# Output products, bias, residual and store of a graph layer moved into the edge loop, with six edge slots and four gather slots

**Profile.** One profiled execution on the slowest core, in us unless ns is written; L12 is line 12 of the kernel. 1 busy time (PEld: TensorE's weight loads), 2 busy tenths in 40 slices (PEclk: granted clock), 3 DMA queues, 4 the chain that ended last, 5 costly groups with the idle time before them and its releaser, 6 DMA issues.

```text
span 681.0 us, 22507 instructions
## 1 busy us (share of the span) xinstructions
PE 603.6 (89%) x7838; PEld 548.6 (81%) x7838; DVE 394.8 (58%) x1484; ACT 310.9 (46%) x444; POOL 460.0 (68%) x473
## 2 busy tenths in 40 slices
PE   0674999999999999999989999999999998989996
PEld 0233898898888888889889888888888987888896
DVE  8855536636656466565564665646646556366346
ACT  2992534535345444454453544535445444344300
POOL 7303777777777777777777777777777777777500
PEclk9986579999999999999999999999999999899999
DMA  9247556656656666666665665566656656556654
GB/s 246 53 139 248 145 148 176 176 155 175 178 159 170 166 176 177 157 178 161 172 176 157 177 175 161 168 162 176 179 157 174 163 171 176 140 173 176 169 135 134
DMA packets 81662, 113.26 MB, mean 166 GB/s; under 512 B 23607, under 2 KB 53407, under 8 KB 81547
## 3 DMA queue, kind: packets, MB, share of 16 engines
q1 hardware_dynamic: 59173, 65.85, 32.7%
q0 software_dynamic: 21904, 44.88, 25.5%
q10 hardware_dynamic: 470, 1.06, 0.6%
HBM read 103.75 MB, written 8.00 MB: 164 GB/s over the span
## 4 chain that ended last, share of the span: by engine, by line
POOL 56%; issue 19%; PE 13%; ACT 5%; DMA 4%; DVE 2%; DVEq 1%; POOLq 0%; SPq 0%; ACTq 0%
POOL gathered L452 56%; PE apply_ps L1014 4%; ACT h L494 2%; PE win_ps L981 2%; DMA gathered<-h_table,gather_idx 2%; PE count_ps L1071 2%; PE count_ps L1072 2%; DMA h<-x 1%; PE count_ps L999 1%; ACT parts L497 1%; PE win_ps L987 1%; PE count_ps L861 1%; DMA h_table<-parts 1%; ACT counts L550 1%; ACT parts L478 0%
## 5 line engine op out<-in xcount | busy, mean ns | idle before, releaser
L452 POOL DMA_INDIRECT gathered<-h_table,gather_idx x455 | 440.0, 967 | 168.6 <-issue 166.5
L550 ACT CAST counts<-count_ps 128x600 f32 (+1 forms) x325 | 231.1, 711 | 319.8 <-PE count_ps L999 307.0
L1014 PE MATMUL apply_ps<-counts,parts 128*128 128x140 bf16 (+1 forms) x3822 | 293.9, 216 | 16.1 <-DVE acc L761 6.4
L1014 PEld LDWEIGHTS apply_ps<-counts,parts 128*128 128x128 bf16 x3822 | 246.5, 100 | 43.0 <-issue 15.5
L981 PE MATMUL win_ps<-hot,edge_rows 128*128 128x64 f32 x1560 | 256.2, 281 | 7.7 <-DMA edge_rows<-edge_attr 7.7
L981 PEld LDWEIGHTS win_ps<-hot,edge_rows 128*128 128x128 f32 x1560 | 219.7, 198 | 11.0 <-issue 7.9
L776 DVE TENSOR_TENSOR counts<-counts,count_ps 128x50 f32 x299 | 112.3, 376 | 185.1 <-ACT counts L550 168.0
L999 PE MATMUL count_ps<-hot_code,hot_lo 128*128 128x325 bf16 x650 | 148.8, 311 | 16.9 <-DVE counts L776 14.6
L743 DVE TENSOR_SCALAR hot_code<-iota_h,code_t 128x650 bf16<-128x650 f16 x325 | 132.7, 408 | 0.1
L742 DVE TENSOR_SCALAR hot_lo<-iota_h,lo_t 128x128 bf16<-128x128 f16 x325 | 87.8, 270 | 3.0 <-PE count_ps L999 3.0
L987 PE MATMUL win_ps<-hot,gathered 128*128 128x64 bf16 x1365 | 78.5, 194 | 3.4 <-DMA gathered<-h_table,gather_idx 3.3
(11 more groups left out here) (104 smaller groups left out, 204.5 us busy)
## 6 DMA issues: line engine op xcount, KB each, us to landing
edge_rows<-edge_attr SPq DMA_DIRECT2D x156, 320.0 KB
gathered<-h_table,gather_idx POOLq DMA_INDIRECT x455
h_table<-parts SPq DMA_DIRECT2D x5, 768.0 KB
out<-h SPq DMA_DIRECT2D x12, 256.0 KB
h<-x SPq DMA_DIRECT2D x5, 512.0 KB, 9.8
edge_rows<-x SPq DMA_DIRECT2D x1, 768.0 KB, 5.4
h_table<-parts SPq DMA_DIRECT2D x1, 576.0 KB
edge_rows<-x SPq DMA_DIRECT2D x1, 512.0 KB
```

What stands on the lines that cost most here:

```text
L452: pool.indirect_dma_start(gathered[:, slot, j, :], None, h_dram, bass.IndirectOffsetOnAxis(ap=gather_idx[:, g, j:j + 1], axis=0)).then_inc ...
L550: act.copy(o.rearrange("p (a q) w -> p a q w", a=2), count_ps[:, 2 * (k % 2):2 * (k % 2) + 2, 0:HALF].rearrange("p a (q w) -> p a q w", w= ...
L1014: last = pe.matmul(apply_ps[:, 0:n], parts[:, m // PARTS, m % PARTS, :], counts[:, i % 2, m // PARTS, 0:n], start=m == 0, stop=m == NT * P ...
```

**Starting point.**

| what | value |
|---|---|
| time, median of 3 runs | 684.33 us (683.28 to 685.27) |
| profiled execution, time | 682.84 us |
| profiled execution, span | 681.0 us |
| PE busy | 603.6 us (89%) |
| PEld busy | 548.6 us (81%) |
| DVE busy | 394.8 us (58%) |
| ACT busy | 310.9 us (46%) |
| POOL busy | 460.0 us (68%) |
| mean granted TensorE clock | 0.966 |

**Reference program.**

```python
h = relu(layernorm(x))                             # 6250 x 128
agg_src  = segment_sum(h[src], dst, 6250)          # 6250 x 128
agg_edge = segment_sum(edge_attr_128, dst, 6250)   # 6250 x 128
out = x + relu(concatenate([h, agg_src, agg_edge], 1) @ W.T + b)
```

**Modification.** The whole output of a group of four tiles is made in the loop, two steps after the last step that adds to it, for 11 of the 13 groups (44 of 49 tiles). TensorE turns the three bf16 parts with a negated identity (12 bf16 matmuls in place of 4 fp32 transposes), and for each tile sums three fp32 products in PSUM (own term and both aggregates) in place of one in the loop and two behind it. VectorE does two operations per group in the loop (bias add into `acc`, then relu with residual) in place of one; x is read back into `h` in four loads inside the loop, and the groups are stored from there. Two groups (5 tiles) are left for the end. The number of slots for edge rows goes from five to six, that for gathered rows from five to four. A small check on the data is added at the start.

```diff
-ESLOTS = 5
-GSLOTS = 5
+ESLOTS = 6
+GSLOTS = 4
...
+STEP_NODES = SPS * SUB * N // E
+LAST_STEP = [-(-(t1 * P + EARLY_NODES) // STEP_NODES) - 1 for t0, t1 in GROUPS]
+FINISHED_IN = [i + 2 for i in LAST_STEP if i + 2 < STEPS]
+LATE = len(FINISHED_IN)
...
 # SyncE, in the loop over sub-blocks
+                    if n % SPS == 3:
+                        i = n // SPS
+                        if 1 <= i <= len(XCH):
+                            load_x(i - 1)
+                        if i - 2 in FINISHED_IN:
+                            store(FINISHED_IN.index(i - 2))
...
 # ScalarE
+            def copy_turned(g):
+                act.wait_ge(turned, g + 1)
+                w = (GROUPS[g][1] - GROUPS[g][0]) * F
+                act.activation(staged_tiles(g), turn_bank(g)[:, 0:w].rearrange("p (t f) -> p t f", f=F), ACT.Copy, scale=-1.0
+                               ).then_inc(turn_copied, 1)
...
 # VectorE
-            def own_term(i):
-                dve.wait_ge(own_done, i + 2)
-                t0, t1 = turn_tiles(i)
-                dve.tensor_tensor(h[:, t0:t1, :], turn_ps[:, 0:(t1 - t0) * F].rearrange("p (t f) -> p t f", f=F),
-                                  b_all[:, :].unsqueeze(1).to_broadcast([P, t1 - t0, F]), ALU.add).then_inc(own_ready, 1)
+            def finish(g):
+                t0, t1 = GROUPS[g]
+                rows = in_use(t1 - 1)
+                s = acc[0:rows, 0, t0 * P:t1 * P].rearrange("p (t f) -> p t f", f=F)
+                dve.wait_ge(group_done, g + 1)
+                dve.tensor_tensor(s, sum_bank(g)[0:rows, 0:(t1 - t0) * F].rearrange("p (t f) -> p t f", f=F),
+                                  b_all[0:rows, :].unsqueeze(1).to_broadcast([rows, t1 - t0, F]), ALU.add).then_inc(group_read, 1)
+                dve.wait_ge(group_read, g + 1)
+                c = max(c for c in range(len(XCH)) if XCH[c][0] <= t0)
+                dve.wait_ge(x_back[c], 32 if XCH[c][1] == NT else 16)
+                hg = h[0:rows, t0:t1, :]
+                dve.scalar_tensor_tensor(out=hg, in0=s, scalar=0.0, in1=hg, op0=ALU.max, op1=ALU.add).then_inc(out_ready, 1)
...
 # TensorE
+            def turn(g):
+                t0, t1 = GROUPS[g]
+                if g < LATE:
+                    pe.wait_ge(group_read, g)
                 for k in range(t1 - t0):
-                    last = pe.transpose(turn_ps[:, k * P:(k + 1) * P], staged[:, k, :], ident[:, :])
+                    for m in range(PARTS):
+                        last = pe.matmul(turn_bank(g)[:, k * P:(k + 1) * P], parts[:, t0 + k, m, :], minus_eye[:, :],
+                                         start=m == 0, stop=m == PARTS - 1)
                 last.then_inc(turned, 1)
...
+            def finish_tile(g, k):
+                t0, t1 = GROUPS[g]
+                if k == 0:
+                    pe.wait_ge(turn_copied, g + 1)
+                if k < t1 - t0:
+                    t, rows = t0 + k, in_use(t0 + k)
+                    o = sum_bank(g)[0:rows, k * F:(k + 1) * F]
+                    pe.matmul(o, staged_tiles(g)[:, k, 0:rows], wt[:, 0, :], start=True, stop=False)
+                    pe.matmul(o, acc[:, 0, t * P:t * P + rows], wt[:, 2, :], start=False, stop=False)
+                    last = pe.matmul(o, acc[:, 1, t * P:t * P + rows], wt[:, 1, :], start=False, stop=True)
+                    if k == t1 - t0 - 1:
+                        last.then_inc(group_done, 1)
...
 # TensorE, in the loop, behind each sub-block
-                        if p == 1 and i % 2 == 0:
-                            turn_rows(i // 2)
-                        if p == 1 and i % 2 == 1:
-                            own_product(i // 2)
+                        if i in FINISHED_IN:
+                            g = FINISHED_IN.index(i)
+                            if p == 0:
+                                pe.wait_ge(apply_added, LAST_STEP[g] + 1)
+                                pe.wait_ge(subs_added, SPS * (LAST_STEP[g] + 1))
+                                turn(g)
+                            if p >= SPS - FB:
+                                finish_tile(g, p - (SPS - FB))
...
 # TensorE, behind the loop
-            pe.wait_ge(sums_ready, 1)
-            for g, (t0, t1) in enumerate(groups):
-                if g >= 4:
-                    pe.wait_ge(last_sum, g - 3)
-                for t in range(t0, t1):
-                    rows = in_use(t)
-                    o = count_ps[0:rows, g % 4, (t - t0) * F:(t - t0 + 1) * F]
-                    pe.matmul(o, acc[:, 0, t * P:t * P + rows], wt[:, 2, :], start=True, stop=False)
-                    last = pe.matmul(o, acc[:, 1, t * P:t * P + rows], wt[:, 1, :], start=False, stop=True)
-                last.then_inc(last_done, 1)
+                pe.wait_ge(sums_ready, 1)
+                for g in range(LATE, len(GROUPS)):
+                    for t in range(FB):
+                        finish_tile(g, t)
```

More of the change, by code:

```diff
@@ L63 @@
 GATHERS = GATHER0[STEPS]
-TURNS = 13
 assert SUBS * SUB == TAIL0
@@ L87 @@
 CHOTS = 5
-TURN = 4
-assert TURN * TURNS >= NT
+EARLY_NODES = 80
+TURNED_AT = 2
 APPLY_FROM, APPLY_TO = 2, (SPS - 1) * J
@@ L105 @@
 FB = 4
[L106 to L110, removed]
+GROUPS = [(t, min(t + FB, NT)) for t in range(0, NT, FB)]
+STEP_NODES = SPS * SUB * N // E
+LAST_STEP = [-(-(t1 * P + EARLY_NODES) // STEP_NODES) - 1 for t0, t1 in GROUPS]
+FINISHED_IN = [i + 2 for i in LAST_STEP if i + 2 < STEPS]
+LATE = len(FINISHED_IN)
+assert len(set(FINISHED_IN)) == LATE and LATE == len(GROUPS) - 2 and SPS * SUB * N % E == 0
+XCH = ((0, 12), (12, 24), (24, 36), (36, NT))
 def gnn_program(nc, x, src, dst, edge, W, b, out):
@@ L129, in gnn_program @@
         parts = sb("parts", [P, NT, PARTS, F], BF16)
-        staged = sb("staged", [P, TURN, F], FP32)
+        staged = sb("staged", [P, FB + 1, F], FP32)
+        minus_eye = sb("minus_eye", [P, P], BF16)
         counts_flat = sb("counts", [P, 2 * HI * CB], BF16)
@@ L144, in gnn_program @@
         gaps = sb("gaps", [ROWS, TPR], FP32)
-        offs_far = sb("offs_far", [1, 2, STEPS], FP32)
+        offs_far = sb("offs_far", [1, 3, STEPS], FP32)
         ident = sb("ident", [P, P], FP32)
@@ L176, in gnn_program @@
         tile_base = lent[0:1, 4 * ROW:4 * ROW + TPR * ROWS].bitcast(I32)
-        minus_eye = gathered[:, 0, 0, 0:P]
         offs = gathered[:, 1, :, :].rearrange("p j f -> p (j f)").bitcast(FP32)[0:1, 0:TPR * ROWS].rearrange("a (i t) -> a i t", t=SPS * J)
@@ L210, in gnn_program @@
         minus_ready = sem("minus_ready")
-        staged_ready, turned, turn_copied = sem("staged_ready"), sem("turned"), sem("turn_copied")
-        own_done, own_ready = sem("own_done"), sem("own_ready")
+        turned, turn_copied = sem("turned"), sem("turn_copied")
+        group_done, group_read, out_ready, stored = (sem(n) for n in ("group_done", "group_read", "out_ready", "stored"))
         h_stored = sem("h_stored")
@@ L236, in gnn_program @@
         g_dve = sem("g_dve")
-        x_back = [sem(f"x_back{c}") for c in range(2)]
-        last_done, last_sum, last_out, out_ready, stored = (sem(n) for n in ("last_done", "last_sum", "last_out", "out_ready", "stored"))
+        x_back = [sem(f"x_back{c}") for c in range(len(XCH))]
         def in_use(r):
@@ L260, in gnn_program, with turn_bank, sum_bank, staged_tiles @@
         g_zero = g_zero[0:1, :]
[L263 to L276, removed]
+        def turn_bank(g):
+            return turn_ps[:, :] if g < LATE else count_ps[:, g - LATE, :]
+        def sum_bank(g):
+            return turn_ps[:, :] if g < LATE else count_ps[:, g - LATE + 2, :]
+        def staged_tiles(g):
+            at = 0 if g <= LATE else FB
+            return staged[:, at:at + GROUPS[g][1] - GROUPS[g][0], :]
         def top(v):
@@ L345, in _, with load_x, store @@
             general = sp.value_load(flag[0:1, 0:1], min_val=0, max_val=1)
[L346 to L351, removed]
+            def load_x(c):
+                t0, t1 = XCH[c]
+                if t1 < NT:
+                    sp.dma_start(h[:, t0:t1, :], x_tiles(x, t0, t1)).then_inc(x_back[c], 16)
+                else:
+                    sp.dma_start(h[:, t0:NT - 1, :], x_tiles(x, t0, NT - 1)).then_inc(x_back[c], 16)
+                    sp.dma_start(h[0:NLAST, NT - 1, :], x[(NT - 1) * P:N, :]).then_inc(x_back[c], 16)
+            def store(g):
+                t0, t1 = GROUPS[g]
+                sp.wait_ge(out_ready, g + 1)
+                if t1 < NT:
+                    sp.dma_start(x_tiles(out, t0, t1), h[:, t0:t1, :]).then_inc(stored, 16)
+                else:
+                    assert t1 - t0 == 1
+                    sp.dma_start(out[t0 * P:N, :], h[0:NLAST, t0, :]).then_inc(stored, 16)
             with sp.If(general):
@@ L363, in _ @@
                             load(step, v * GSTEPS + step, g_in[k])
-                sp.wait_ge(sums_ready, 1)
-                x_loads(X1[1], x_back[0])
-                x_loads(X2[1], x_back[1])
+                for c in range(len(XCH)):
```

(84 more changed lines are left out.)

**Outcome.** The kernel now needs 0.94% more time.

With the change the kernel takes 690.79 us (median of 4 runs, 687.60 to 695.30) against 684.80 us before (median of 4). The four runs of each, taken in pairs, give a mean ratio of 1.0094, 95% interval 1.0060 to 1.0129. It is slower by about 6 us. The profiled execution of the kernel after is the fastest of its four, 687.60 us, with a mean granted TensorE clock of 0.965; that of the other three was 0.951 to 0.953.

A forecast was written before the change was run, and what follows sets the result against it. TensorE, not GpSimd, was taken to set the loop's pace. The tail's -18.5 us and the loop's +11 us summed to -7.5 us, giving 676.5 us, 80% range 666 to 686 us.

The forecast's parts named there:

- The tail gives back 18 to 19 us: Behind the loop: 44 tiles taken out save 19.6 us, and the last group's larger sum and store add about 1 us.
- TensorE's added work in the loop is 22 us: In the loop: the moved products put 19.6 us on TensorE, and bf16 matmuls for transposes some 2 us more.
- Half of that falls into idle time, 11 us: In the loop: of about 29 us TensorE idle, somewhat less than half is filled, 11 us; the loop grows about 11 us.
- VectorE and ScalarE have room: In the loop: VectorE and ScalarE were said to have room; no size was given.
- TensorE stays at full clock: In the loop before: TensorE was read as busy 414.47 of 440 us at full clock; no clock loss entered the sum.
- TensorE, not GpSimd, sets the pace of the loop: In the loop: the two engines run level before; with the change TensorE sets the pace as the loop grows about 11 us.
- The slots cost or bring little: In the loop: the sixth edge slot brings nothing; four gather slots cost little, as GpSimd keeps ahead by fewer.
- The strongest way to slower: In the loop: no TensorE wait filled, in-order waits for turned copy and slots add 5 us, 693 us; chance of slower 0.13.

**Why the prediction was wrong: idle time on average is not room at one place.**

The forecast was 676.5 us, faster by 7.5 us, in a range of 666 to 686 us; measured were 690.79 us against 684.80 us before. The main cause of the loss is VectorE's finishing of a group of output tiles, two operations of 0.68 and 0.69 us in a row, at a place where TensorE's next count product already waits for VectorE. TensorE stands there for 1.7 us in each of five steps, and behind four of these five waits its granted clock fell from 2.4 to 1.2 GHz for 3.4 us. With only these two operations moved, one at a time, behind count additions of the next sub-block, the kernel took 678.5 us: 12.3 us less than with the change as it was made, and 6.6 us less than before it. That is close to the forecast, but not by its sum: in that kernel the loop grew by 17.7 us, where the forecast had 11. With two VectorE operations of the same size, and a wait for their end, added at that place of the kernel before, and no work added to TensorE, that kernel rose by 16.8 us.

Step by step:

- **The tail gives back 18 to 19 us: right.** From the last sum of the loop to the end were 28.6 us before and 9.8 us after, 18.8 us less.
- **TensorE's added work in the loop is 22 us: roughly right.** TensorE is busy 25.9 us longer in the loop, of which the stretches at the lower clock explain 6.8 us by estimate (five of 3.4 us at half rate lose 8.5 us, the one of before loses 1.7 us). That leaves 19.1 us; with the finishing operations moved TensorE is busy 21.5 us longer, 19.8 us without what the clock costs.
- **Half of that falls into idle time, 11 us: wrong.** TensorE's idle time in the loop was 34.0 us before and 33.1 us after, so on balance 0.9 us was filled, as five new waits took 8.4 us; with the finishing operations moved it was 30.2 us, or 3.8 us filled. Of TensorE's 32 us of waits between 110 and 650 us in the kernel before, 27 us were for answers from VectorE and ScalarE. That work standing elsewhere in TensorE's order cannot go into such waits is an argument from this, not a test.
- **VectorE and ScalarE have room: wrong, and the step that turned the sign.** VectorE is busy 309.69 of 542.30 us in the loop before, but this is an average. Between the end of one sub-block and the next count addition it has a sum and a one-hot matrix to do, and the finishing operations went in behind these. Even with the finishing operations moved away, TensorE waited 0.34 to 0.65 us for VectorE at that place of the five steps. In the five steps that count ten tiles of edges no wait above half a microsecond lies within 3 us of them; in the five that count fifteen TensorE stood 1.67 to 1.69 us behind each. This price was not in the sum, nor was the fall of the clock behind it.
- **TensorE stays at full clock: taken for granted, and wrong.** The loop before showed full clock nearly throughout, and the forecast kept it. In the kernel after the clock was at 1.2 GHz for 17 us of the loop, and before for 3.4 us. By the Trainium skill ("TensorE: Matmul & The Clock Gate", "Part 1: The HAM clock gate"), a monitor sets TensorE's clock by how busy it has been lately, with 1.2 GHz for an idle array and 2.4 GHz for a busy one. The traces agree in this: behind four of the five waits of 1.67 to 1.69 us the clock was at 1.2 GHz for 3.4 us, and six products of one form took 0.70 us there and 0.42 us at full clock. The same page of the Trainium skill ("HAM oscillation — how this bites in real kernels") describes a loop that pays for a fall of the clock in every round because one wait returns in every round; here the fall came in four rounds of the five.
- **TensorE, not GpSimd, sets the pace of the loop: right.** In the chain of work that ended last GpSimd has 56% of the span before and 6% after, TensorE 13% and 64%.
- **The slots cost or bring little: right, but not for the reason given.** With five edge and five gather slots in the changed kernel it took 690.0 us, and the 0.8 us less lie within the spread of the runs. The reason was that GpSimd keeps ahead by fewer than four slots; with four it waited 13.9 us for a slot between 100 and 600 us, and with five 2.4 us. That this cost next to nothing fits GpSimd no longer setting the pace.
- **The strongest way to slower, no wait filled and 5 us of in-order waits for the turned copy and the slots: right in its first half, and near the measured time by luck.** That way ended at 693 us; but the long waits were for the count addition behind VectorE's finishing, not for the turned copy or for slots, and the clock was not in it.

Not settled: the waits and the falls of the clock behind them were not separated by a run of their own. From the traces, moving the two operations took 2.8 us of idle time and 4.5 us of busy time out of the loop of the profiled executions, 7.3 us together; the medians differ by 12.3 us, and the profiled execution of the changed kernel was its fastest, so part of the difference lies in executions whose trace is not at hand. Their mean granted clock points to the lower level: 0.951 to 0.953 in the other three of the changed kernel, against 0.965 to 0.973 in all five with the operations moved. Nor is it settled why the steps that count ten tiles show no such wait, or whether it matters more that the two operations were moved or that they were set apart.

**What to carry to other kernels.**

Here work that was moved under a busy engine was paid almost in full (3.8 us of 19.8 us went into idle time at best); count on idle time only after finding which wait the work fills. Before adding work to an engine with a low busy share, look at what it does at the point of insertion and who waits for it there, and put the work one operation at a time behind an instruction after which that engine itself waits. A wait of TensorE can cost as much again in clock behind it (1.7 us of waiting, then 3.4 us at half rate, which by estimate lose 1.7 us), so a few such waits are worth removing even in a loop of hundreds of microseconds.

**What the runs showed of the hardware.**

A single wait of 1.34 to 1.81 us in a stream of dense matmuls was often followed by a fall of the granted clock to 1.2 GHz: in the loops of the five profiled executions behind 11 of 18 such waits. In the changed kernel the fall came 1.5 to 1.9 us after the matmuls had resumed and lasted 3.4 us each time; there one wait of 1.67 us and one of 1.43 us had no fall behind them. The length of the wait does not settle how long the fall lasts: in the changed kernel with five edge and five gather slots, waits of 1.78 and 1.75 us had 6.8 us at the lower level, one of 1.67 us had 3.4 us, and two of 1.67 and 1.69 us had none. Of the five waits of 2.25 to 2.65 us, made by the added VectorE operations, four had 6.8 us and one had none; a wait of 2.87 us for gathered rows had 3.4 us. Waits of 0.6 to 1.1 us had no fall that a longer wait does not explain.
